# The second layer of a two-layer transformer block: other orders at its ends, GpSimd work in row pieces, rows kept on chip, expert weights loaded earlier

**Profile.** How to read it: one execution, slowest core, us unless ns; L and a number is a source line. 1 busy time by engine, 2 the same in 40 slices (tenths; PEclk the granted TensorE clock), 3 DMA queues, 4 the chain that set the end, 5 groups by cost and what they waited for, 6 DMA issues and landing times. The chain is left out here.

```text
span 2788.0 us, 41511 instructions
## 1 busy us (share of the span) xinstructions
PE 2005.4 (72%) x12156; PEld 978.7 (35%) x12157; DVE 1846.9 (66%) x4102; ACT 1293.1 (46%) x2828; POOL 1170.4 (42%) x1200
## 2 busy tenths in 40 slices
PE   4567777778775499991458788788888888873780
PEld 1233444444443388881112222222222222221450
DVE  3346778777768355552447888888888887853564
ACT  0244444435342266661136766566666666650230
POOL 1212446544455300004443546565565644435480
PEclk7688898899897799995569999999999899986795
DMA  3355554543227576772373223222222212100688
GB/s 104 105 154 175 170 178 156 172 153 99 83 80 228 154 217 217 217 218 88 98 264 85 71 73 94 83 79 76 72 81 70 82 40 60 46 17 9 165 173 261
DMA packets 352588, 346.42 MB, mean 124 GB/s; under 512 B 93356, under 2 KB 321827, under 8 KB 352410
## 3 DMA queue, kind: packets, MB, share of 16 engines
q1 hardware_dynamic: 296746, 231.97, 28.3%
q0 software_dynamic: 43264, 107.56, 12.8%
q10 hardware_dynamic: 12400, 4.74, 0.6%
HBM read 176.64 MB, written 182.50 MB: 129 GB/s over the span
## 5 line engine op out<-in xcount | busy, mean ns | idle before, releaser
L1896 DVE TENSOR_REDUCE negmax_l<-side_l 128x1 f32<-128x512 f32 x1024 | 673.5, 682 | 190.7 <-PE side_l L2143 187.7
L1854 ACT ACTIVATE pt_l<-st_l 128x512 f32<-128x512 f32 x1024 | 552.0, 595 | 315.9 <-PE st_l L2155 309.9
L2143 PE MATMUL side_l<-ks_l,qs_l 48*128 48x512 bf16 x1024 | 358.8, 416 | 89.7 <-DVE negmax_l L1896 71.8
L2155 PE MATMUL st_l<-qs_l,ks_l 51*128 51x512 bf16 x1024 | 342.0, 412 | 74.2 <-DMA qs_l<-mparts_l 65.5
L783 DVE TENSOR_REDUCE negmax_l<-side_l 128x1 f32<-128x384 f32 (+3 forms) x512 | 241.0, 483 | 184.1 <-PE side_l L1111 180.3
L742 ACT ACTIVATE wall<-st_l 128x256 f32<-128x256 f32 (+3 forms) x512 | 200.3, 435 | 260.6 <-PE st_l L1124 250.4
L2163 PE MATMUL pv_l<-pt_l,vb_l 128*32 128x512 f32 x2048 | 298.6, 657 | 12.2 <-ACT oT_l L1764 10.5
L560 POOL DMA_INDIRECT xs_d<-hb_l,gidx x192 | 196.5, 1023 | 96.8 <-issue 56.1
L1110 PE MATMUL side_l<-wall 96*128 96x384 bf16 (+3 forms) x512 | 167.0, 329 | 95.2 <-DVE negmax_l L783 72.7
L1645 POOL DMA_INDIRECT yk_l<-ys_d,gidx x192 | 190.7, 993 | 45.0 <-issue 41.1
L2143 PEld LDWEIGHTS side_l<-ks_l,qs_l 48*128 48x128 bf16 x1024 | 75.2, 96 | 380.0 <-DVE negmax_l L1896 251.0
(11 more groups left out here) (357 smaller groups left out, 4022.5 us busy)
## 6 DMA issues: line engine op xcount, KB each, us to landing
xs_d<-zrow_l POOLq DMA_DIRECT2D x32, 1024.0 KB, 6.0
xin_e<-xs_d SPq DMA_DIRECT2D x64, 512.0 KB, 4.4
ys_d<-y_e SPq DMA_DIRECT2D x64, 512.0 KB, 3.2
wall<-q_stack SPq DMA_DIRECT2D x32, 384.0 KB
qs_l<-q_stack SPq DMA_DIRECT2D x128, 96.0 KB
acc_d<-hb_l POOLq DMA_DIRECT2D x2, 4608.0 KB
wall<-in_L_ffn_w_experts SPq DMA_DIRECT2D x8, 1024.0 KB, 9.6
base_d<-xb_l SPq DMA_DIRECT2D x16, 512.0 KB, 3.3
```

The lines of the kernel that those rows point to most:

```text
L1854: act(pt[:, s % 2, ORDER[o], :], st[:, (g * 4 + o) % 3, :], ACT.Exp, scale=scale).then_inc(exp_done, 1)
L1896: V.tensor_reduce(negmax[:, u % 2, max_col(j), s:s + 1], side[:, n % 3, :], axis=AX.X, op=ALU.max, negate=True).then_inc(items, 1)
L2143: mm(side[:, n % 3, :], qs[k][r:r + RD, h, s * P:(s + 1) * P], ks[k][r:r + RD, :], start=True, stop=True).then_inc(mx_done, 1)
L2155: mm(st[:, n % 3, :], ks[k][r:r + KR, s * P:(s + 1) * P], qs[k][r:r + KR, h, :], start=True, stop=True).then_inc(st_done, 1)
```

**Starting point.**

| what | us |
|---|---|
| time, median of three runs | 2791.12 |
| the profiled execution | 2789.84 |
| its span in the profile | 2788.0 |
| TensorE busy | 2005.4 (72%) |
| VectorE busy | 1846.9 (66%) |
| ScalarE busy | 1293.1 (46%) |
| GpSimd busy | 1170.4 (42%) |
| first gather of the second layer to its first row maximum | 1274.03 to 1361.77 |
| last copy of an attention product to the experts' first transfer | 2493.49 to 2593.48 |
| experts' first transfer to the last sum's first | 2593.48 to 2730.48 |
| last sum | 2730.48 to 2788.0 |

**Reference program.**

```python
# x: (8, 512, 256); mod: six vectors for each batch
for layer in (0, 1):
    sa, ca, ga, sb, cb, gb = silu(c) @ wmod
    x = x + ga * attention(layernorm(x) * (1 + ca) + sa)
    x = x + gb * experts(layernorm(x) * (1 + cb) + sb)

def attention_1(x, Wq, Wk, Wv, memory, memory_norm, memory_weight):
    q, k, v = x @ Wq.T, x @ Wk.T, x @ Wv.T
    qh = q.reshape(b, s, 4, 8, 8)                  # 4 queries for each of 8 heads of width 8
    kh, vh = k.reshape(b, s, 8, 8), v.reshape(b, s, 8, 8)
    probs = softmax(einsum('bsqhd,bthd->bqhst', qh, kh) / sqrt(8))
    a_dot = einsum('bqhst,bthd->bsqhd', probs, vh)
    sigma_q = elu(q.reshape(b, s, 4, 64))
    a_mem = sigma_q @ memory / (sigma_q @ memory_norm)
    w = sigmoid(memory_weight)
    return a_dot * (1 - w) + a_mem * w

def experts_1(x, ...):                             # 32 experts, top 4 of 3 of 8 groups, capacity 160
    slots_token, slots_w = route(x)                # rows over the capacity are dropped
    Xp = x[slots_token].reshape(32, 160, 256)
    Y = (silu(Xp @ W_gate) * (Xp @ W_up)) @ W_down
    out = zeros.at[slots_token].add(Y * slots_w)
    return out + (silu(x @ shared_gate.T) * (x @ shared_up.T)) @ shared_down.T
```

**Change tried.**

- Both ends of the second attention stage get orders of their own. `first_batch` (all engines) adds the gathered rows tile by tile on VectorE, normalises on VectorE, uses the PSUM banks that attention does not need yet, and `store_first` stores each part of the projections as it is ready. GpSimd starts the gathers before its memsets. `last_batch` does the last batch's residual sum half on VectorE and half on GpSimd, normalises on VectorE, and most scatters of the batch before come behind the last batch's rows.
- Full-width GpSimd operations (128x1024) become four of 128x256, in both layers.
- The rows `x` of all batches stay on chip to the last sum: `base_d` is neither written in the second layer nor read in the last sum. The gates of the last sum are loaded in the experts' stage.
- Weights of the second layer's experts get a place of their own for all 32 experts (`we`), which the attention's buffers share. Those of the first 16 are loaded during the last batch's attention, the others behind it.
- Queries are stored with the row order (head, half) changed, so that a partition's two halves lie side by side in HBM; the permuted copy of `Wq` goes. The memory read takes two products of 130 columns in place of two accumulated ones of 260.

```diff
--- before.py
+++ after.py
...
                         pool.wait_ge(gates_ld, 16 * (b + 1))
-                        rows = att[:, :, :, :].rearrange("p g i n -> p i g n")
-                        TT(rows, rows, gates[:, 0, :].rearrange("p (g n) -> p g n", g=G).unsqueeze(1).to_broadcast([P, QB, G, 4 * D]),
-                           ALU.mult).then_inc(c_att, 1)
+                        for i in range(QB):
+                            last = TT(att[:, :, i, :], att[:, :, i, :], gates[:, 0, :].rearrange("p (g n) -> p g n", g=G), ALU.mult)
+                        last.then_inc(c_att, 1)
...
-    q_units = q_stack.rearrange("r b (g d h t) s -> t r (b g) d h s", d=D, t=RT, h=HS)
+    q_units = q_stack.rearrange("r b (t g d h) s -> t r b g d h s", d=D, t=RT, h=HS)
+    q_rows = q_stack.rearrange("r b (q h) s -> h r b q s", h=HS)
...
+        WE, after_a = 3 * C, mem.we_early
+        taken = [0]
+
+        def carve(words):
+
+            taken[0] += words
...
+        low = carve(CC * S).rearrange("p (m s) -> p m s", m=CC)
+        elu = carve(CC * S).rearrange("p (m s) -> p m s", m=CC)
+        assert taken[0] >= after_a * WE
+        qs = [carve(HS * S // 2).bitcast(BF16).rearrange("p (h s) -> p h s", h=HS) for k in range(NBUF)]
...
+        oT = carve(S)
+        att = carve(2 * G * QB * 4 * D).rearrange("p (k g i n) -> p k g i n", k=2, g=G, i=QB)
...
                         r = RG * t + RD + p
                         sp.dma_start(qs[k][r:r + 1, :, :].rearrange("a h (i q) -> a (h i) q", q=P),
                                      mparts[t * HS * QB:(t + 1) * HS * QB, u % 2, p, :]).then_inc(mrow[k], 16)
+
+            def load_weights(e):
+
+                sem_ = mem.we_in[0 if e < after_a else 1]
+                for n, w in ((0, "gate"), (1, "up")):
+                    sp.dma_start(mem.we[:, e * WE + n * C:e * WE + (n + 1) * C].rearrange("p (c i) -> p c i", c=CC),
...
-                if t == 8 and live(z):
-                    sp.wait_ge(base_ok, z + 1)
-                    sp.dma_start(rows_of(mem.base_d, z), xb[:, z % 2]).then_inc(base_st[z % 2], 16)
...
+            def store_first():
+
+                for q, done in enumerate((a_p0, a_p1, a_p2)):
+                    for m in range(CC):
+                        sp.wait_ge(done, m + 1)
+                        for _, r0, step, n in [run for run in a1["q_runs"] if run[0] == q]:
+                            dst = q_rows[m][r0:r0 + step * (n - 1) + 1:step, 0].rearrange("r q s -> q r s")
+                            sp.dma_start(dst, parts[:, m, q, :].unsqueeze(1).to_broadcast([P, n, S])).then_inc(stored, 16)
+                    sp.wait_ge(done, 3)
+                    for _, r0, step, n in [run for run in a1["k_runs"] if run[0] == q]:
+                        dst = k_stack[r0:r0 + step * (n - 1) + 1:step, 0].rearrange("r q s -> q r s")
+                        sp.dma_start(dst, parts[0:GD, 2, q, :].unsqueeze(1).to_broadcast([GD, n, S])).then_inc(stored, 16)
+                    if q == 1:
+                        sp.wait_ge(a_v, 1)
+                        sp.dma_start(mem.v_blocks[1][0].rearrange("g p i w -> p i g w"), vs[:, :, :, :]).then_inc(stored, 16)
+
             load_base(0)
-            for p in (-2, -1):
-                for t in range(TICKS):
-                    side_work(p, t)
+            load_base(1)
+            store_first()
             sp.wait_ge(init, NBUF)
...
-            for p in (B, B + 1):
-                for t in range(TICKS):
-                    side_work(p, t)
-            for k in range(2):
-                sp.wait_ge(base_st[k], 16 * (B // 2))
+                    if u == U - G and s == 0:
+                        sp.wait_ge(stored, NST * B)
+                        sp.wait_ge(a_mps, QB * B)
+                        sp.wait_ge(x_ok, B)
+                        sp.wait_ge(a_elu, B)
+                    if u >= U - G and s != 2:
+                        e = (u - U + G) * 3 + (0, 1, 0, 2)[s]
+                        if e < after_a:
+                            sp.wait_ge(pv_done, u * QB + s)
+                            load_weights(e)
+            side_work(B, 0)
+            sp.wait_ge(pv_done, U * QB)
+            sp.wait_ge(evac, U)
+            sp.wait_ge(o_turned, U)
+            for e in range(after_a, E):
+                if e == 26:
+                    sp.wait_ge(c_var, B)
+                load_weights(e)
...
             do = Chain(pool, pown)
-            for k in range(NBUF):
-                g.memset(ks[k][:, :], 1.0).then_inc(init, 1)
-            g.memset(half[:, :], -0.5).then_inc(cleared, 1)
-            for k in range(2):
...
-            pool.wait_ge(cleared, 9)
+
+            def clear():
+
+                for k in range(NBUF):
+                    g.memset(ks[k][:, :], 1.0).then_inc(init, 1)
+                for k in range(2):
+                    g.memset(hb[:, k], 0.0).then_inc(cleared, 1)
+                g.memset(lower[:, :, :], 1.0).then_inc(cleared, 1)
...
+            def scatter(z, first, count):
+
+                if first == 0:
+                    pool.wait_ge(d_w, z + 1)
+                    pool.wait_ge(d_listed, z + 1)
+                    pool.wait_ge(c_hrow, 2 * z + 2)
+                for n in range(first, first + count):
+                    tile, k = n // K, n % K
+                    g.indirect_dma_start(out=mem.xs1_d[0:SLOT1 + 1, :],
+                                         out_offset=bass.IndirectOffsetOnAxis(ap=sidx[:, z % 2, tile, k:k + 1], axis=0),
+                                         in_=hb[:, z % 2, tile, :], in_offset=None,
+                                         bounds_check=SLOT1, oob_is_err=False).then_inc(sent[z % 2], 16)
+
+            def add_shared(z):
+
+                pool.wait_ge(g_gated, 2 * z + 2)
+                for i in range(QB):
+                    last = TT(x[:, z, i], x[:, z, i], gated[:, i], ALU.add)
+                last.then_inc(base_ok, 1)
...
+            def last_rows(b):
+
+                pool.wait_ge(finished, G * (b + 1))
+                pool.wait_ge(a_mem, QB * (b + 1))
+                pool.wait_ge(c_ld, 16 * (b + 1))
+                for i in range(QB // 2, QB):
+                    do(sum_rows(b, i))
+                    do(TT(t4[:, i], t4[:, i], gates[:, 0, :], ALU.mult))
+                    TT(x[:, b, i], x[:, b, i], t4[:, i], ALU.add).then_inc(tail_x1, 1)
+
...
-                        do(TT(acc[:, a % 2], acc[:, a % 2], gate0[:, :].unsqueeze(1).to_broadcast([P, QB, C]), ALU.mult))
+                        for i in range(QB):
+                            last = TT(x[:, a, i], x[:, a, i], gate0[:, :], ALU.mult)
+                        do(last)
                     if t == 1:
-                        TT(x[:, a % 3], acc[:, a % 2], base_in[:, :, :], ALU.add).then_inc(x_ok, 1)
+                        for i in range(QB):
+                            last = TT(x[:, a, i], x[:, a, i], base_in[:, i], ALU.add)
+                        last.then_inc(x_ok, 1)
...
                     if t == 10:
-                        if b >= 2:
-                            pool.wait_ge(base_st[b % 2], 16 * (b // 2))
-                        TT(xb[:, b % 2], x[:, b % 3], t4[:, :, :], ALU.add).then_inc(c_x1, 1)
+                        for i in range(QB):
+                            last = TT(x[:, b, i], x[:, b, i], t4[:, i], ALU.add)
+                        last.then_inc(c_x1, 1)
...
-
-            for t in range(TICKS):
-                side_work(-2, t)
-            for t in range(TICKS):
-                side_work(-1, t)
+                        shift_rows(b)
+
+            g.memset(half[:, :], -0.5).then_inc(cleared, 1)
+            for i in range(QB * K0):
+                gather(i)
+            pool.wait_ge(a_var, 1)
+            pool.wait_ge(cleared, 1)
+            TT(rstd[:, 0], mv[:, 0, :, 1], half[:, :], ALU.pow).then_inc(a_rstd, 1)
+            clear()
...
-            for p in (B, B + 1):
-                for t in range(TICKS):
-                    side_work(p, t)
+
+            b, z = B - 1, B - 2
+            add_shared(z)
+            last_rows(b)
+            scatter(z, 0, 2)
+            pool.wait_ge(c_var, b + 1)
+            TT(rstd[:, 1], mv[:, 1, :, 1], half[:, :], ALU.pow).then_inc(c_rstd, 1)
+            scatter(z, 2, 2)
+            expert_rows(b)
+            shift_rows(b)
+            scatter(z, 4, QB * K - 4)
+            scatter(b, 0, QB * K)
+            add_shared(b)
...
+            def first_batch():
+
+                for cc in range(CC):
+                    modulate(0, cc, 0, 0, a_turn, a_h, st[:, cc])
+                projected(0)
+                projected(1)
+                second_part(0)
+                projected(2)
+                second_part(1)
+                second_part(2)
...
+            def last_batch(b):
+
+                for cc in range(CC):
+                    modulate(1, cc, b, 6, c_turn, c_h, st[:, cc])
+                wait(c_lps, b + 1)
```

(192 more changed lines are left out.)

264 lines of the change are left out of this document (139 added, 125 removed).

**Estimate beforehand.** The kernel was taken as bound differently in each stage, the change acting mostly where one batch runs alone through a chain of engines; 22 + 24 + 3 + 13 + 10 - 4 = 68 us gave 2723 us, between 2694 and 2758 us.

**After the run.** The edit saved 3.5% of the run time.

| | kernel before | kernel after |
|---|---|---|
| median, us | 2790.2 (2788.31 to 2795.64, 4 runs) | 2691.87 (2685.87 to 2700.93, 4 runs) |
| profiled execution, us / its span, us | 2789.84 / 2788.0 | 2693.15 / 2691.4 |
| granted TensorE clock, mean of the span | 0.863 | 0.866 |

The ratio of the times is 0.9647, with a 95% interval from 0.9616 to 0.9678: 98 us or 3.5% less, where 68 us were forecast.

The account below looks back on a forecast made before the run.

Parts of the forecast that it names:

- Head: Second layer's head: row-by-row VectorE sums, free PSUM banks and early stores save 10 us up to the statistics, about 12 behind.
- Tail: Second layer's tail: sum split over two engines, earlier batch's scatters behind it, last scatter's end 24 us earlier; scatters stay.
- Pieces: Steady part, both layers: quarter GpSimd pieces give back about half of VectorE's accumulation stall (695 against 490 ns), some 10 us.
- Weights fetched ahead: Last batch of the second attention: the traffic of weights loaded early costs about 4 us.
- The experts: Second layer's experts: GpSimd's accumulating transfers set 3.5 us an expert, 112 us in all; earlier start gives 3 us.
- The strongest way to a slower kernel: Weight transfers ahead in SyncE's queue stall each last-batch unit over 10 us, head's gain drowns: near 2805 us; slower 0.02.
- Last sum: Last sum: base rows and gates, 5 of some 18 MB, need no transfer there any more, which saves 13 us.

**Why the forecast had the direction and half the terms right, and came out 30 us too small.**

The main cause of the gain is the orders written out at the second layer's two ends. Here the head is the stretch from the first layer's last expert result to the second layer's first row maximum, the tail that from the last attention product to the experts' first transfer. They take 52.5 of the 96.6 us of span: 22.8 us in the head and 29.7 us in the tail. With the old order at the head alone put back, the head grew from 75.9 to 103.5 us and the kernel took 2716.3 us instead of 2691.9; with that at the tail put back, the tail grew from 70.3 to 100.9 us and the kernel took 2716.0 us. There one batch runs alone through a chain of engines, so a us taken out of the chain is about one of the time: 24 us of it each for 27.6 and 30.7 us of stretch, where single stretches elsewhere scatter by up to 10 us.

- **Head, forecast 22 us, 10 of them up to the statistics and 12 behind: right in both parts, 10.7 and 12.1 us.** The row sums moved from two full-width GpSimd operations of 2.34 us each, with waits around them, to VectorE pieces of 0.43 us behind each gathered row. From the last gathered row to the first row maximum it was 56.1 us and is 38.3 us; the rest is the gathers' earlier start.
- **Tail, forecast 24 us: right in kind, a little small, 29.7 us.** The scatters were not made cheaper (0.97 us and 0.30 us of issue each, as before). The last batch's rows no longer wait behind the earlier batch's scatters, and the last scatter ends 58.5 instead of 89.7 us behind the last evacuation.
- **Pieces, forecast 10 us in both layers: this is the step that failed.** The first layer alone became 23.5 us shorter. Full-width pieces put back into the kernel after made it 27.7 us longer (the kernel 2716.1 us), and quarter pieces put alone into the kernel before made it 21.4 us shorter (2767.2 against 2788.1 us). In the second attention, where the forecast had looked, it was 4.5 us (6 us between the means of all kernels with and without quarters there, which scatter by up to 10 us). The forecast took one group of that stage, VectorE's accumulation of 695 ns against 490 ns undisturbed, expected half of the difference back (it was a quarter, 647 ns), and let it stand for both layers. The first layer's own groups told more: a cast of 16x128 elements at 580 ns (281 with quarter pieces), a 128x256 subtraction at 2016 ns (798), 32 us of VectorE's busy time in all. And VectorE is what TensorE waits for there: its wait for the row maxima fell from 72.7 to 61.3 us, that for the transfer behind the cast from 43.1 to 40.1 us. These two are 14 of the 23.5 us; by which waits the other 9 went was not followed. Busy time alone wouldn't have told: in the second attention VectorE got 21 us back as well (830.3 to 809.5 us).
- **Why the pieces act at all:** in the cases looked at, a VectorE instruction with two inputs beside a long GpSimd one ends when that one ends. In the first layer of the kernel before, the subtraction named above began at 302.12 us and took 2.55 us beside a GpSimd operation of 2.34 us from 302.05 us. Another case of that kernel:

```profile
2531.24 2.70 DVE L1953 TENSOR_TENSOR bi_l<-sc_l,gbias 128x128 f32<-128x128 f32 x1
...
2531.43 2.35 POOL L1732 TENSOR_TENSOR hb_l<-hb_l,gates_l 128x1024 f32<-128x1024 f32 x1
```

The same VectorE operation takes 277 ns on the mean in the attention stage; here it ends at 2533.94, just behind GpSimd's 2533.78. Reductions don't show it: one of 128x768 elements read from SBUF takes 945 ns before and 946 ns after in the first layer, and the row maximum 682 and 681 ns, though that one reads PSUM. The Trainium skill, on its page "SBUF — State Buffer", section "Who interferes with whom", says that a VectorE instruction with two SBUF inputs contends with a GpSimd instruction that reads SBUF, that a copy, cast or tensor_scalar in a 2-port mode contends with GpSimd too, that whoever issues first keeps the shared ports for its whole instruction, and that tensor_reduce on trn2 never contends. The trace agrees in the durations: 2.70 against 0.277 us, 580 against 281 ns, and 945 against 946 ns. In which mode the cast ran, no trace shows. The order of issue can't be read either: VectorE's record begins 0.19 us before GpSimd's in the case shown and 0.07 us behind it in the first layer's, and it was the long one both times.
- **Setup: a term that was missed, 5.3 us.** The diff loads the memory rows by four small transfers instead of sixteen, each about 0.62 us of issue on ScalarE's queue. The last of these is issued at 33.7 instead of 42.3 us, and the first load of the next stage goes out at 46.2 instead of 51.5 us. In the kernel after, VectorE's last copy of turned weights ends at 45.7 us, so that chain holds the end now. With twelve such loads added to the kernel after, that load was back at 51.6 us.
- **Weights fetched ahead, forecast a cost of 4 us: it cost 8.6 us and bought nothing that shows.** With all weights loaded behind the last product, the last batch's attention (eight units, one for each key head) took 109.0 us, as before the change, instead of 117.8 us, the tail took 70.1 us as against 70.3, and the kernel took 2680.3 us. The loss is the place in SyncE's queue: in the last batch the row maxima's transfers went out 9.8 us in sum after they were ready, 0.6 us with the weights behind. From issue to product the first one took 5.24 and 5.22 us, although the core moved 80 and 29 GB/s. The experts hardly needed them earlier: GpSimd's accumulating transfers (1.55 and 1.33 us, with 0.3 us behind each) follow each other at 3.5 us an expert in all three kernels, as the forecast had said, and the experts took 137.0 us before, 134.5 us after and 136.8 us with all weights loaded late, in a scatter of 132.4 to 137.0 us. The strongest way to a slower kernel, over 10 us of stall in every unit of the last batch, was this same mechanism sized too high: the first four units of that batch took 15.0 to 16.2 us instead of 12.0 to 15.0 us, 10.4 us in all, and the other four no more than before.
- **Last sum, forecast 13 us: 16.9 us.** Rows kept on chip don't come back by transfer; VectorE's wait for transfers fell from 44.0 to 29.5 us.

In sum 5.3 + 23.5 + 22.8 + 4.5 - 8.6 + 29.7 + 2.6 + 16.9 = 96.7 us, against 96.6 us of span. Of the 29 us that the forecast of 68 lacked, the pieces are 18 (28.0 against 10), the tail 6, the setup 5 and the last sum 4; the weights take 5 back.

It stays open what the weights would cost in another queue, which no run tried, and which single part of the two new orders (VectorE's row sums, the free PSUM banks, the early stores, the place of the scatters) gives how much: each order was put back whole.

**What to carry to other kernels.**

Size a contention between two engines stage by stage, from the short instructions of unchanged shape that are longer there than elsewhere, and not from one group of one stage; cutting a long GpSimd operation into quarters costs GpSimd time and can still win where TensorE waits for VectorE. Where one batch runs alone at the end of a pipeline, write its order out by hand and put everything that the next stage doesn't wait for behind it. Before fetching data ahead, look at what paces the stage that uses them: if it is another engine, the fetch only disturbs the stage that it runs in. And look at which queue issues it: the issues themselves stand ahead of short transfers that somebody waits for.

**What the hardware showed beside.**

- The new head has a stall of its own: its first normalising piece, 128x256, took 4.58 us at 1275.65, where the other three took about 0.40 us each. GpSimd's memsets, which the new order puts there, run from 1275.58 to about 1280.1 us, and the piece ends at 1280.23. That the memsets block it is read from the times only; no run moved them alone.
- Two engines that split one sum take turns: in the tail a VectorE piece of 128x256 took 0.42 us where it began first and 0.83 us beside GpSimd's next pieces, themselves 0.79 us. Whether the split pays is not shown. VectorE's six pieces took from 2448.27 to 2453.01 us and GpSimd's six to 2453.58 us; an estimate for all twelve on VectorE, at 0.42 us each, is 5.0 us, about the same.
- In the first layer GpSimd's operations in quarters took 0.77 to 1.02 us each where the whole took 2.34 to 2.44 us: a third to two thirds more GpSimd time for the same work.
